# An RWKV layer and a mixture of experts on one core: the setup and the tile pipeline reordered, and ScalarE storing the units' rows through its own transfer queue

## The chip, the cores and the metric

One core of a Trainium2 chip runs the whole program. The metric is the device time of one execution in microseconds, lower is better. PE is TensorE (the matrix engine), DVE is VectorE, ACT is ScalarE, POOL is GpSimd, and SP is SyncE, which in this kernel only issues transfers and waits.

## The reference, cut to what matters

```
x = x + layernorm(attn(layernorm(x)))        # x: 8 x 1024 x 128, f32
x = x + layernorm(ffn(layernorm(x)))

attn: xx = shift(x) - x;  xk, xv, xr, xg = x + xx * maa_*        # 128 channels, 16 heads of 8
      r, k, v = xr @ Wr.T, xk @ Wk.T, xv @ Wv.T;  g = gelu(xg @ Wg.T)
      per head, in chunks:  y = (r k * Wmat) v + r state * wb ;  state = ws * state + (k * wk) v
      out = (groupnorm(y) * ln_w + ln_b) * g @ Wo.T
ffn:  shared = gelu_tanh(x @ Wfc_s + bfc_s) @ Wproj_s + bproj_s  # 128 -> 512 -> 128
      gate = top 2 of 8 of softmax(x @ Wr), scaled to sum to 1
      routed = sum over e of gate_e * (gelu_tanh(x @ Wfc[e] + bfc[e]) @ Wproj[e] + bproj[e])
      out = shared + routed
```

## The kernel before

**Tiles and slots.** The 8192 tokens are 16 tiles of 512 (TILES). The kernel is a software pipeline written out by hand: a counter z runs over 361 slots, and every engine walks the same slots in its own program, doing in slot z what the tables at the top of the file give it. `tile_at(z, stage)` gives the tile t for which z = 16 t + stage, so a new tile enters each 16 slots, and the `Z_*` constants say in which slot of its life a tile has each step. Nothing but semaphores ties the engines together: an engine does its slots in order, and what waits holds back all that stands behind it on that engine. A slot takes 2.0 to 2.6 us.

**A tile's life.** Statistics of x on DVE (`a_stats`, Z_STATS), the reciprocal root on POOL (`a_rstd`), the shift on DVE (`nmr`), normalization on ACT (`a_xn`), its f16 low half on DVE (`a_xl`), two transposes by DMA issued by SP (`a_xT`), projections to r, k, v on PE (`a_prj`, slots 8 to 11) evicted by ACT (`a_ev`), the gate g on PE and ACT (`a_g`, slot 12, with the exact gelu, whose table ACT must load, and load back for the tanh gelu). Then POOL scales r and k (`a_kr`: kend and rpow, slot 13) and builds the outer products k v of two heads at a time (`a_kv`, 8 of them, Z_KV + p, into 3 rotating buffers). PE multiplies each by the head's 128 x 128 decay matrix (`a_toep`, slots 15 to 22, line 1225), and DVE multiplies by r and sums (`a_prod`, slots 16 to 23: one product, two reductions). Then y (slot 24), group norm, gate, Wo, residual, second layernorm (up to slot 40), a transpose (41), router logits on PE (44), top 2 on DVE (`route`, `place`, 45 and 47), and the scatter of the tile's rows to its experts' rows in HBM by POOL's indirect transfers (`scatter`, from Z_SCAT = 54, four slots).

**Groups and units.** Tiles are taken in groups of 2, 3, 4, 4, 2 and 1. When a group's last tile is placed, DVE builds a small table of which expert each block of 128 rows has (`blocks`, in the slot of `place`). The feed-forward work is in 60 units of 512 rows: 16 shared ones (S, one for each tile, its first layer in slots 44 to 47) and 44 routed ones (X) of four blocks each. A unit takes 4 slots for its first layer (`fc`, 4 parts, two PSUM banks in turn, so part j waits for the gelu of part j - 2) and 4 for its second (`proj`); ACT has a gelu per part (`gelu`), and evicts the result in the unit's slot 8 (`evict`, to yw, two buffers). In its slot 9 SP stores it (`y_store`: one transfer for S, four for X, their rows looked up from the table). SP also loads routed rows ahead, by a DMA transpose per block (`x_load`, three buffers xX, two units ahead), fills the row tensors with zeros (`fill`), loads the shared result (`c_acc`) and stores the output tiles (`f_store`). The first routed unit stands in slot 80. When a group's units are all stored, POOL gathers each tile's two rows per token (`gather`, 8 indirect transfers), DVE combines, ACT squares (`f_sq`), POOL takes the root (`f_rs`), DVE writes ob (`f_out`), and SP stores it.

**Weights of the experts.** Nine sets (one shared, eight routed) are prepared while the first tiles run, set i from slot PREP0 + PREP_STEP i = 4 + 6 i. SP loads it (`w_load`), POOL subtracts the last row from all 128 (`w_sub`), then SP loads the bias into that last row (`w_bias`, one slot later), ACT makes the f16 high half (`w_fc_hi`) and the projection (`w_proj`), and POOL makes the low half (`w_low`). The first routed unit waits for all nine.

**Setup.** Before the slots ACT computes 16 decay tables (`toep`, 128 x 128 each), then evicts the transposed weights; DVE centres V, mixes the weights with the maa vectors (`wm`), centres the bias rows and Wo. SP issues all seven remaining loads of x.

Of the kernel before, what the change touches and what calls it, by code (L numbers as in the profile page):

```python
# [13 lines left out]
H, N = 16, 8  # L14
# [4 lines left out]
E = 8  # L19
# [81 lines left out]
for k, n in enumerate(X_NO):  # L101
    g = UNITS[n][1]
    z = 16 * LAST[g] + Z_SCAT + 5
# [50 lines left out]
def build(nc, x, maa_k, maa_v, maa_r, maa_g, decay, faaaa, wr, wk, wv, wg, wo, ln_w, ln_b,  # L154
          wfc_s, bfc_s, wproj_s, bproj_s, w_router, wfc, bfc, wproj, bproj, out):
    ctx = ExitStack()
    with ctx:
# [49 lines left out]
        kv = [sb(f"kv{i}", [P, TOK]) for i in range(3)]  # L207
# [44 lines left out]
        def one_row(name, n, dt=F32):  # L252
# [35 lines left out]
            "wmix wa_ev late_t late_ev late_lo r_sub br_zero br_n br_hi "  # L288
# [57 lines left out]
        def _(sp):  # L346
# [11 lines left out]
            sp.dma_start(xd[:, 0, Q:2 * Q, :], xv[:, 0, Q:2 * Q, :]).then_inc(s["x_in1"], 16)  # L358
            sp.dma_start(wrt[:, :], w_router).then_inc(s["rest_in"], 16)
# [8 lines left out]
            def w_load(i):  # L368

                e = E if i == 0 else i - 1  # L370
                if i >= 2:
                    sp.wait_ge(s["w_lo"], i - 1)
                    sp.wait_ge(s["w_pr"], J * (i - 1))
                sp.dma_start(w_fc[i % 2], wfc[e] if e < E else wfc_s).then_inc(s[f"w_in{i % 2}"], 16)
                src = wfc[e] if e < E else wfc_s
                sp.dma_start(w_last[i % 2][:, :], src[C - 1:C, :].rearrange("a c -> (a c)").partition_broadcast(P))\
                  .then_inc(s[f"w_in{i % 2}"], 16)
                src = wproj[e] if e < E else wproj_s
                sp.dma_start(w_pr[i % 2].rearrange("p (j c) -> p j c", c=C), src.rearrange("(j p) c -> p j c", p=P))\
                  .then_inc(s[f"w_in{i % 2}"], 16)  # L380

            def w_bias(i):
                e = E if i == 0 else i - 1
                sp.wait_ge(s["w_sub"], i + 1)
                sp.dma_start(w_fc[i % 2][P - 1:P, :], bfc[e:e + 1, :] if e < E else bfc_s.rearrange("(a c) -> a c", a=1))\
                  .then_inc(s[f"w_row{i % 2}"], 16)

# [6 lines left out]
            rows = [sp.alloc_register(f"row{i}") for i in range(2 * BLK)]  # L394

            def row_regs(g, i, half):
                mine = rows[BLK * half:BLK * half + BLK]
                sp.load(mine, table(g)[:, i, 1, :])
                return [sp.snap(r, min_val=0, max_val=ROWS[g] - P) for r in mine]
# [20 lines left out]
            def x_load(k, b):  # L420
                n = X_NO[k]
                g, i = UNITS[n][1:]
                if b == 0:
# [5 lines left out]
                    blocks_at[k] = row_regs(g, i, 0)  # L429
# [4 lines left out]
            def y_store(n):  # L434
                if UNITS[n][0] == "S":
                    sp.wait_ge(s["y_ev"], n + 1)
                    sp.dma_start(shared_of[UNITS[n][1]], yw[n % 2][:, :]).then_inc(s[f"y_st{n % 2}"], 16)
                    return
                g, i = UNITS[n][1:]
                vs = row_regs(g, i, 1)  # L440
                sp.wait_ge(s["y_ev"], n + 1)
                for b, v in enumerate(vs):
                    sp.dma_start(rows_of[g][bass.ds(v, P), :], yw[n % 2][:, qs(b)]).then_inc(s[f"y_st{n % 2}"], 16)  # L443
# [1044 lines left out]
```

## Time and profile before

| | us |
|---|---|
| median of 3 runs | 909.76 (903.91 to 909.98) |
| the profiled execution | 905.93 |
| its span, first to last instruction | 904.2 |
| PE busy | 741.6 |
| DVE, POOL, ACT busy | 583.2, 531.1, 432.9 |
| mean granted TensorE clock | 0.941 of full |

A time beside an engine is the sum of its instructions' durations. SP's are issues of transfers, not counted as busy. The profiled execution is one of its own, 3.8 us under the median of the three.

### The profile page before, as it was taken

Reading aid. Unit: us, or ns where it says so; the run is one execution under the profiler, and the core shown is the slowest. Engines: PE = TensorE matmul, PEld = TensorE weight load, DVE = VectorE, ACT = ScalarE, POOL = GpSimd, SP = SyncE. Lnnn points to the kernel's source line nnn. Section 1 sums busy time; section 2 is a strip of 40 time slices with the busy share of each in tenths; the row PEclk is TensorE's granted clock in tenths of the full one; section 3 lists DMA queues with packets and bytes.
Section 4 is the critical chain, followed back from the end, with each engine's and each line's share of the span. In section 5 each row is a group of like instructions: output and inputs, shape, how many; then the busy total and the mean of one; then the engine's idle time right before and its main releaser. Section 6 shows DMA issues by size and latency. Waiting matters only on the chain.

```text
span 904.2 us, 20902 instructions
## 1 busy us (share of the span) xinstructions
PE 741.6 (82%) x6172; PEld 606.6 (67%) x6172; DVE 583.2 (64%) x1782; ACT 432.9 (48%) x1063; POOL 531.1 (59%) x594
## 2 busy tenths in 40 slices
PE   1375675779998999979899999899999999978830
PEld 1143363549787886859697888787878888867720
DVE  2486897888777696959787678678886331102221
ACT  3545656255555455454555545554554544433410
POOL 4266466456555558585465666766557475174653
PEclk9989798879999999989999999999999999999975
DMA  6634445144552437262523535353335454354631
GB/s 188 187 96 159 109 134 180 30 151 130 162 148 84 147 98 207 67 191 74 156 70 108 137 95 130 74 132 91 96 90 146 139 141 107 92 130 103 157 109 44
DMA packets 168638, 110.56 MB, mean 122 GB/s; under 512 B 95939, under 2 KB 140107, under 8 KB 168534
## 3 DMA queue, kind: packets, MB, share of 16 engines
q1 hardware_dynamic: 160342, 92.43, 35.6%
q0 software_dynamic: 8192, 16.79, 7.0%
q8 instruction: 59, 0.97, 0.5%
q14 instruction: 45, 0.37, 0.1%
HBM read 24.22 MB, written 65.01 MB: 99 GB/s over the span
## 4 chain that ended last, share of the span: by engine, by line
PE 55%; DVE 16%; issue 8%; SPq 7%; POOL 5%; ACT 4%; DMA 3%; POOLq 0%; DVEq 0%; ACTq 0%
PE bank L1225 54%; POOL yg L617 3%; SPq L431 3%; DVE prod L905 2%; DVE y L915 2%; DMA yg<-in_L_ffn_bfc 2%; SPq L443 1%; DMA xX<-rows 1%; POOL rows L600 1%; DVE y L948 1%; DVE gsq L937 1%; ACT ob L751 1%; DVE y L914 1%; PE bank L1274 1%; DVE acum L1012 1%
## 5 line engine op out<-in xcount | busy, mean ns | idle before, releaser
L1225 PE MATMUL bank<-wexp,hid 128*128 (+1 forms) x1920 | 262.5, 280 | 1.8 <-ACT yw L744 1.1
L1225 PEld LDWEIGHTS bank<-wexp,hid 128*128 128x128 f32 x1920 | 242.9, 193 | 12.7 <-issue 4.1
L738 ACT ACTIVATE hid<-bank 128x512 f32<-128x512 f32 x240 | 141.2, 595 | 188.9 <-PE bank L1225 184.4
L1225 PE MATMUL bank<-kv,toep 128*128 128x256 f32 x512 | 145.4, 411 | 27.6 <-DVE prod L905 15.3
L1225 PE MATMUL bank<-xX,wexp 128*128 128x128 f16 x2112 | 153.1, 221 | 11.1 <-DMA xX<-rows 9.4
L617 POOL DMA_INDIRECT yg<-rows,slots x128 | 124.7, 975 | 44.5 <-issue 36.4
L600 POOL DMA_INDIRECT rows<-xhl,slots x128 | 126.7, 990 | 37.0 <-issue 36.1
L1225 PEld LDWEIGHTS bank<-xX,wexp 128*128 x2112 | 127.0, 98 | 24.2 <-issue 13.5
L576 POOL TENSOR_TENSOR kv<-rkv 128x512 f32<-128x512 f32 x128 | 135.3, 1073 | 12.4 <-PE bank L1225 12.4
L1225 PEld LDWEIGHTS bank<-kv,toep 128*128 128x128 f32 x512 | 93.9, 202 | 45.9 <-issue 27.9
L905 DVE TENSOR_TENSOR prod<-bank,rkv 128x512 f32<-128x512 f32 x128 | 87.0, 680 | 9.0 <-PE bank L1225 6.9
L914 DVE TENSOR_REDUCE y<-prod 128x32 f32<-128x256 f32 x128 | 79.1, 618 | 5.8 <-DVE prod L905 0.5
L915 DVE TENSOR_REDUCE y<-prod 128x32 f32<-128x256 f32 x128 | 77.7, 607 | 0.0
L1096 DVE SCALAR_TENSOR_TENSOR acc<-yg,gk,acc 128x128 f32<-128x128 f32 x128 | 35.0, 345 | 57.7 <-DMA acc<-shared 38.8
L1225 PE MATMUL bank<-xTt,wexp 128*128 128x512 f16 x192 | 54.9, 396 | 18.0 <-ACT hid L738 12.5
L1225 PE MATMUL bank<-wa_lo,xta 128*128 128x384 f16 x128 | 44.8, 350 | 30.2 <-DMA xta<-xha 21.8
L1225 PE MATMUL bank<-wa_hi,xta 128*128 128x384 f16 x256 | 67.2, 347 | 0.0
L1104 DVE SCALAR_TENSOR_TENSOR ob<-acc,frs,xres 128x128 f32<-128x128 f32 x64 | 18.2, 346 | 70.3 <-POOL frs L538 70.3
L661 ACT ACTIVATE rkv<-bank 128x384 f32<-128x384 f32 x64 | 30.9, 488 | 54.5 <-PE bank L1225 54.3
L744 ACT ACTIVATE yw<-bank 128x512 f32<-128x512 f32 x60 | 35.8, 597 | 39.2 <-PE bank L1225 38.7
L536 POOL TENSOR_SCALAR ave<-amv 128x4 f32<-128x4 f32 x16 | 3.1, 192 | 76.3 <-DVE amv L864 76.0
L926 DVE TENSOR_REDUCE v<-sq 128x64 f32<-128x512 f32 x16 | 11.0, 686 | 47.3 <-ACT sq L702 43.5
(184 smaller groups left out, 1085.9 us busy)
## 6 DMA issues: line engine op xcount, KB each, us to landing
rows<-zeros SPq DMA_DIRECT2D x140, 256.0 KB, 3.6
rows<-yw SPq DMA_DIRECT2D x176, 64.0 KB
shared<-yw SPq DMA_DIRECT2D x16, 256.0 KB
acc<-shared SPq DMA_DIRECT2D x16, 256.0 KB
out<-ob SPq DMA_DIRECT2D x16, 256.0 KB
xres<-in_L_attn_x SPq DMA_DIRECT2D x7, 512.0 KB, 7.3
xX<-rows SPq DMA_TRANSPOSE x176
yg<-in_L_ffn_Wfc SPq DMA_DIRECT2D x8, 256.0 KB, 2.6
```

The costliest lines, as they stand in the source:

```text
L431: sp.dma_start_transpose(dst[:, b], rows_of[g][bass.ds(blocks_at[k][b], P), :].bitcast(F16))\
L576: pool.tensor_tensor(kv[n % 3][:, :].rearrange("p (f n m) -> p f n m", n=N, m=N), k.unsqueeze(3).to_broadcast([P, 2 * Q, N, N]), v.unsquee ...
L600: pool.indirect_dma_start(out=rows_of[g].bitcast(F16), out_offset=bass.IndirectOffsetOnAxis(ap=slots[:, 2 * Q * u + i:2 * Q * u + i + 1], ...
L617: pool.indirect_dma_start(out=yg[u % 2][:, P * i:P * (i + 1)], out_offset=None, in_=rows_of[g], in_offset=bass.IndirectOffsetOnAxis(ap=slo ...
L661: return act.activation(o, i, ACT.Copy, scale=scale)
L738: act.activation(hid[:, n % 2, j, :], bkF[j % 2][:, :], ACT.Gelu_apprx_tanh, scale=FC_DESCALE)\
L744: act.activation(yw[n % 2][:, :], bkP[:, :], ACT.Copy, scale=PROJ_DESCALE).then_inc(s["y_ev"], 1)
L905: dve.tensor_tensor(prod[n % 2][:, :].rearrange("p (f n m) -> p f n m", n=N, m=N), bkT[n % 2][:, :].rearrange("p (f n m) -> p f n m", n=N, ...
L914: dve.tensor_reduce(y4[:, 2 * p], p5[:, 0], AX.X, ALU.add)
L915: dve.tensor_reduce(y4[:, 2 * p + 1], p5[:, 1], AX.X, ALU.add).then_inc(s["a_red"], 1)
L1096: dve.scalar_tensor_tensor(out=a, in0=yg[u % 2][:, (Q * k + q) * P:(Q * k + q + 1) * P], scalar=gk[:, 2 * Q * u + Q * k + q:2 * Q * u + Q ...
L1225: return pe.matmul(o, lhsT, rhs, start=start, stop=stop, **k)
```

## The change

- **Order of the pipeline.** The steps from the statistics to the edge copy come up to nine slots earlier (Z_STATS 0 to -7, Z_RSTD 1 to -4, Z_NMR 2 to 0, Z_XN 3 to 1, Z_XL 4 to 3, Z_XT 5 to 4, Z_EDGE 7 to 6). The outer products are made in slots 14, 14, 15, 15, 16, 17, 18, 19 in place of 14 to 21, with five kv buffers in place of three. Z_XL2 goes from 40 to 41, the block table gets a slot of its own (Z_BLOCKS = 49, was 47), the scatter starts at 52 in place of 54. From this the loads of routed rows, the fills and the last gathers and outputs move by up to ten slots. The units keep their slots.
- **Experts' weights.** Slots 10 + 8 i in place of 4 + 6 i. SP loads the bias row four slots before the subtraction, after waiting for the weights' landing, and the subtraction leaves the last row out. ACT does the projection before the high half.
- **Setup.** ACT evicts the transposed weights before the decay tables; the tables are made in three parts, four of the heads in slot 1 ahead of the weights' high half, the rest behind it. DVE makes the first tile's shift before it mixes the weights, and centres bias rows and Wo after the weights' low half. The triangular mask comes in two halves. PE waits for each thing where it is used. SP loads the first expert's weights before the router's, and batch b of x in slot 32 b - 20 (its tiles are 2 b and 2 b + 1).
- **The stores.** ACT issues the units' stores, at the head of the unit's slot 9, in place of SP.

```diff
-Z_STATS, Z_RSTD, Z_NMR, Z_XN, Z_XL, Z_XT, Z_EDGE, Z_PRJ, Z_G = 0, 1, 2, 3, 4, 5, 7, 8, 12
-Z_KR, Z_RT, Z_KVM, Z_ST, Z_INT, Z_KV, Z_TOEP, Z_RS, Z_Y = 13, 14, 15, 16, 17, 14, 15, 16, 24
+Z_STATS, Z_RSTD, Z_NMR, Z_XN, Z_XL, Z_XT, Z_EDGE, Z_PRJ, Z_G = -7, -4, 0, 1, 3, 4, 6, 8, 12
+Z_KR, Z_RT, Z_KVM, Z_ST, Z_INT, Z_TOEP, Z_RS, Z_Y = 13, 14, 15, 16, 17, 15, 16, 24
+Z_KV = (14, 14, 15, 15, 16, 17, 18, 19)
...
-Z_XST, Z_XRS, Z_XN2, Z_XL2, Z_XT2, Z_LG, Z_ROUTE, Z_RANK, Z_PLACE = 36, 37, 38, 40, 41, 44, 45, 46, 47
-Z_SCAT = 54
-PREP0, PREP_STEP = 4, 6
+Z_XST, Z_XRS, Z_XN2, Z_XL2, Z_XT2, Z_LG, Z_ROUTE, Z_RANK, Z_PLACE = 36, 37, 38, 41, 41, 44, 45, 46, 47
+Z_BLOCKS, Z_SCAT = 49, 52
+PREP0, PREP_STEP = 10, 8
...
             def w_bias(i):
...
-                sp.wait_ge(s["w_sub"], i + 1)
+                sp.wait_ge(s[f"w_in{i % 2}"], 48 * (i // 2 + 1))
...
-            w_load(0)
-            w_load(1)
-            for b in range(1, B):
-                sp.dma_start(xd[:, b, :, :], xv[:, b, :, :]).then_inc(s[f"x_in{b + 1}"], 16)
             for z in SLOTS:
+                for b in range(1, B):
+                    if z == 32 * b - 20:
+                        sp.dma_start(xd[:, b, :, :], xv[:, b, :, :]).then_inc(s[f"x_in{b + 1}"], 16)
...
-                for n in STORE_AT.get(z, ()):
-                    y_store(n)
+                if z == Z_XT:
+                    w_load(1)
                 for i in range(EXP):
-                    if z == PREP0 + PREP_STEP * i + 1:
+                    if z == PREP0 + PREP_STEP * i - 4:
                         w_bias(i)
-                    if z == PREP0 + PREP_STEP * i + 5 and i + 2 < EXP:
+                    if z == PREP0 + PREP_STEP * i + 8 and i + 2 < EXP:
                         w_load(i + 2)
...
@@ GpSimd
-                past(pool, "a_toep", n - 2)
+                past(pool, "a_toep", n - KB + 1)
...
@@ ScalarE
+            rows = [act.alloc_register(f"to{i}") for i in range(BLK)]
+
+            def y_store(n):
+                if UNITS[n][0] == "S":
+                    act.wait_ge(s["y_ev"], n + 1)
+                    act.dma_start(shared_of[UNITS[n][1]], yw[n % 2][:, :]).then_inc(s[f"y_st{n % 2}"], 16)
+                    return
+                g, i = UNITS[n][1:]
+                act.wait_ge(s["t_n"], NT * (g + 1))
+                act.load(rows, table(g)[:, i, 1, :])
+                act.wait_ge(s["y_ev"], n + 1)
+                for b, r in enumerate(rows):
+                    v = act.snap(r, min_val=0, max_val=ROWS[g] - P)
+                    act.dma_start(rows_of[g][bass.ds(v, P), :], yw[n % 2][:, qs(b)]).then_inc(s[f"y_st{n % 2}"], 16)
...
             act.activation(dexp[:, 0:1], dcol[:, 0:1], ACT.Exp).then_inc(s["set_a"], 1)
+            act.wait_ge(s["setup_t"], 1)
+            copy(pcol[:, :], bkP[:, 0:NB]).then_inc(s["setup_ev"], 1)
+            for i in (V_, R_, K_, G_):
+                act.wait_ge(s["setup_t"], 5)
+                copy(wst[:, i, :], (bkA, bkB, bkC, bkT0)[i][:, 0:C]).then_inc(s["setup_ev"], 1)
...
                 for n in EVICT_AT.get(z, ()):
                     evict(n)
+                for n in STORE_AT.get(z, ()):
+                    y_store(n)
...
                 if z == Z_XN:
+                    decays(range(HP // 2))
                     act.wait_ge(s["wmix"], 2)
                     copy(wa_hi[:, :, :, :], wm, W_SCALE).then_inc(s["wa_ev"], 1)
+                    decays(range(HP // 2, H))
...
@@ VectorE
                 u = tile_at(z, Z_PLACE)
                 if u is not None:
                     place(u)
-                    if u in LAST:
-                        blocks(LAST.index(u))
+                u = tile_at(z, Z_BLOCKS)
+                if u in LAST:
+                    blocks(LAST.index(u))
...
@@ TensorE
-            pe.wait_ge(s["set_a"], 4)
-            pe.wait_ge(s["setup_ev"], 6)
             for z in SLOTS:
                 for n, j in FC_AT.get(z, ()):
                     fc(n, j)
                 if z == Z_PRJ:
-                    pe.wait_ge(s["late_lo"], 4)
+                    pe.wait_ge(s["setup_ev"], 5)
+                    pe.wait_ge(s["wa_low"], 1)
```

## Rows read from the trace of the kernel before

**Rows 1.** The page, part 1: busy time of each engine, share, instructions
```profile
PE 741.6 (82%) x6172; PEld 606.6 (67%) x6172; DVE 583.2 (64%) x1782; ACT 432.9 (48%) x1063; POOL 531.1 (59%) x594
```

**Rows 2.** Table by stage: length, then busy time of each engine, clock, DMA
```profile
33.00:115.00 82.00, 52.04 (x226) 31.34 (x224) 57.69 (x148) 47.93 (x152) 48.06 (x45) 0.85 0.43 128
115.00:201.00 86.00, 59.92 (x328) 43.22 (x329) 72.63 (x205) 40.81 (x104) 49.71 (x54) 0.84 0.37 123
...
500.00:700.00 200.00, 192.40 (x1701) 162.29 (x1700) 154.23 (x473) 103.52 (x231) 132.72 (x143) 0.99 0.42 111
...
768.00:865.00 97.00, 85.92 (x856) 74.49 (x854) 19.41 (x71) 36.66 (x98) 51.75 (x59) 0.96 0.48 125
865.00:904.20 39.20, 2.12 (x17) 1.68 (x15) 8.20 (x30) 4.43 (x25) 16.83 (x20) 0.56 0.22 61
```

**Rows 3.** Timeline of setup: start, duration, engine, what, idle before
```profile
8.00 1.12 PE L1231 MATMUL bank<-ident,hid 128*128 128x128 f32 x4
...
11.82 4.76 ACT L788 ACTIVATE toep<-hid,lwb 128x128 f32<-128x128 f32 x16
11.84 13.12 SPq L460 DMA_DIRECT2D xres<-in_L_attn_x  x7
...
16.54 0.74 ACT L661 ACTIVATE hid<-bank 128x128 f32<-128x128 f32 x4
...
20.50 0.69 DVE L1129 TENSOR_TENSOR hid<-hid 128x512 f32<-128x512 f32 x1
...
25.79 1.65 ACT L667 ACTIVATE xn<-xres,anm,ars 128x128 f32<-128x128 f32 x4 [8.26 <-DVE anm L868]
...
28.85 2.61 SPq L407 DMA_TRANSPOSE xta<-xha  x2
...
32.69 0.48 PE L1225 MATMUL bank<-wa_lo,xta 128*128 128x384 f16 x1 [21.79 <-DMA xta<-xha]
```

**Rows 4.** Who waited for whom: us in total, times, longest
```profile
ACT wexp L661 <- DMA yg<-in_L_ffn_bfc: 26.5, 7, 7.4
...
PE bank L1225 <- ACT hid L738: 12.5, 10, 1.6
PE bank L1225 <- POOL kend L562: 12.4, 4, 5.6
...
PE bank L1225 <- DMA xX<-rows: 9.4, 5, 4.8
...
PE bank L1225 <- DVE tbl L1083: 8.0, 4, 2.7
...
PE bank L1225 <- ACT rkv L661: 5.0, 2, 4.2
```

**Rows 5.** ScalarE's timeline in slots 12 and 13 of a steady round
```profile
236.62 1.09 ACT L738 ACTIVATE hid<-bank 128x512 f32<-128x512 f32 x2
```

**Rows 6.** PE's timeline there: third and fourth part of the shared unit
```profile
237.27 0.82 PE L1225 MATMUL bank<-xTt,wexp 128*128 128x512 f16 x3 [1.21 <-ACT hid L738]
...
239.39 0.81 PE L1225 MATMUL bank<-xTt,wexp 128*128 128x512 f16 x3
```

**Rows 7.** SP's store by line: ns min/median/max, and the table load
```profile
L443 SPq DMA_DIRECT2D rows<-yw x176: 332/333/1800, 229.7 to 877.0; - x176
...
L398 SPq TENSOR_LOAD <-tbl x88: 294/306/1051, 191.2 to 874.8; - x88
```

**Rows 8.** VectorE's timeline: first and last of a block table's 12 operations
```profile
279.81 0.15 DVE L1058 TENSOR_SCALAR cnt_i<-bank 1x8 int32<-1x8 f32 x1 [0.65 <-PE bank L1225]
...
282.43 0.18 DVE L1083 SCALAR_TENSOR_TENSOR tbl<-exf,rof 1x32 int32<-1x32 f32 x1
```

**Rows 9.** Timelines at the end: last eviction, its store, the last tile's gather
```profile
867.16 0.60 ACT L744 ACTIVATE yw<-bank 128x512 f32<-128x512 f32 x1 [0.27 <-PE bank L1225]
...
875.42 1.88 SPq L443 DMA_DIRECT2D rows<-yw  x4
...
878.77 1.05 POOL L617 DMA_INDIRECT yg<-rows,slots  x1 [5.62 <-DMA rows<-yw]
```

More of the change, by code:

```diff
@@ L206, in build @@
         rkv = sb("rkv", [P, 3, TOK])
-        kv = [sb(f"kv{i}", [P, TOK]) for i in range(3)]
+        KB = 5
+        kv = [sb(f"kv{i}", [P, TOK]) for i in range(KB)]
         prod = [sb(f"prod{i}", [P, TOK]) for i in range(2)]
@@ L392, in fill, with row_regs @@
                   .then_inc(s[f"zfill{g}"], 16)
[L394 to L399, printed above, removed]
+            rows = [sp.alloc_register(f"row{i}") for i in range(BLK)]
+            def row_regs(g, i):
+                sp.load(rows, table(g)[:, i, 1, :])
+                return [sp.snap(r, min_val=0, max_val=ROWS[g] - P) for r in rows]
             def a_xT(t):
@@ L620, in gather @@
                             ap=slots[:, 2 * Q * u + i:2 * Q * u + i + 1], axis=0)).then_inc(s[f"c_in{u % 2}"], 16)
+            a_rstd(0)
             for z in SLOTS:
                 t = tile_at(z, Z_RSTD)
-                if t is not None:
+                if t:
                     a_rstd(t)
@@ L649, in _ @@
                     gather(u, part)
-                if z == 1:
-                    pool.wait_ge(s["toep_e"], H)
-                    pool.affine_select(out=toep[:, :, :], in_=toep[:, :, :], compare_op=ALU.is_ge, fill=0.0,
-                                       base=-1, pattern=[[0, H], [1, P]], channel_multiplier=-1)\
+                if z in (2, 3):
+                    half = slice((z - 2) * HP, (z - 1) * HP)
+                    pool.wait_ge(s["toep_e"], half.stop)
+                    pool.affine_select(out=toep[:, half, :], in_=toep[:, half, :], compare_op=ALU.is_ge, fill=0.0,
+                                       base=-1, pattern=[[0, HP], [1, P]], channel_multiplier=-1)\
                         .then_inc(s["toep_m"], 1)
+                if z == 5:
+                    pool.wait_ge(s["rest_in"], 16 * 2)
+                    pool.tensor_tensor(wrt[:, :], wrt[:, :], wrtb[:, :], ALU.subtract).then_inc(s["r_sub"], 1)
         @block.scalar
@@ L1155, in _ @@
                 t = tile_at(z, Z_NMR)
-                if t is not None:
+                if t:
                     nmr(anm, amv, ars, "a_rs", "a_nmr", t)
@@ L1167, in _ @@
                                              op0=ALU.mult, op1=ALU.subtract).then_inc(s["late_lo"], 1)
-                    dve.wait_ge(s["toep_m"], 1)
-                    for h in range(H):
-                        dve.scalar_tensor_tensor(out=toep[:, h, :], in0=ident[:, :], scalar=lwb[:, H + h:H + h + 1],
-                                                 in1=toep[:, h, :], op0=ALU.mult, op1=ALU.add)\
-                           .then_inc(s["toep_d"], 1)
                 u = tile_at(z, Z_X1)
@@ L1181, in _ @@
                     nmr(xnm, xmv, xrs, "b_xrs", "b_nmr", u)
-                u = tile_at(z, Z_XL2)
-                if u is not None:
-                    b_xl(u)
                 u = tile_at(z, Z_ROUTE)
@@ L1448, in _ @@
                     b_ynT(u)
+                if z == Z_O:
+                    pe.wait_ge(s["late_lo"], 3)
                 u = tile_at(z, Z_O)
```

135 lines of the change are left out of this document (68 added, 67 removed).

## Prediction, made before the changed kernel was run

> **What bounds the kernel now.** I read the page's busy times first, then the table by stage, then the waits, and last the timelines of the places where PE stands still. The page [rows 1] has PE busy for 741.6 of 904.2 us, more than any other engine, so time can come only from the 162.6 us in which PE does nothing, or be lost by adding to them. The table by stage [rows 2] says where they lie. In the steady part PE works 192.4 of 200 us: each engine there may lose much and nothing is seen, unless it makes PE wait. The ramp (PE first projects at 32.69 us [rows 3], the first routed unit starts near 201 us) has 30.0 idle us of 82 and 26.1 of 86. Ahead of the ramp PE stands for nearly the whole setup. The last feed-forward stage has 11.1 of 97, and after 865 us PE has 2.1 us of work in 39: the last unit's rows are stored, gathered, combined, normalized and written out. So there are four places: setup, ramp, steady part, end. The edits touch all four.
>
> **Setup.** PE has the weights transposed at 8.00 + 1.12 = 9.12 us and then nothing to do for over 20 us. ScalarE first computes 16 decay tables, 4.76 us, and evicts the four weights behind them (0.74 us together); VectorE then works on the weights until 20.50 + 0.69 = 21.19, on bias rows and Wo until 25.6, and only then is the first tile's shift made that ScalarE's normalization waits for (8.26 us idle) [rows 3]. After the change the evictions end at 9.12 + 0.74 = 9.9. The weights took 21.19 - 17.28 = 3.9 us from the evictions' end, so they are mixed at 13.8. The shift comes before them, near 11.2. Normalization (1.65 + 0.63) can run from about 11.9 to 14.2 and VectorE's low half to 15.0. From the transposes' issue to PE's first matmul it was 32.69 - 28.85 = 3.84 us, which gives 18.9. The other branch, four decay tables at 0.3 and the weights' high and low halves (1.04 and 1.23, which follow on in that timeline), ends at 17.7 and is covered. PE starts **13.8 us earlier**. The seven loads of x hold SP's queue for 13.12 us before. They are spread now, 1.9 us at a time, each 13 slots ahead of its reader: nothing on the path while SP has slack, up to 1.9 us each in the ramp if not.
>
> **Ramp.** The first tile's outer products wait 5.6 us more because GpSimd stands in line behind an expert's low half, which waits for ScalarE, which waits for a bias row's DMA. ScalarE waited 26.5 us for such rows, and through it PE 4.2 us at once [rows 4]. In the new order the bias row is loaded before the subtraction, four slots ahead (SP's new wait for the weights' landing comes four slots, some 9 us, after their issue; the tile transposes behind it in SP's queue are held only if that landing takes longer), and the first expert's low half stands behind the first tile's GpSimd work. That is -5.6 and -4.2. Of the other 46 us idle in the ramp I can name no owner that the edits remove for certain: the weights' preparation lasts longer now (to slot 78 in place of 54, two slots before the first routed unit needs it), and VectorE is busy 72.6 of the 86 us [rows 2], which is a floor of its own. I take -4, between +4 (the last expert is late by two slots of the ramp, 168 us / 72 slots = 2.3 us each) and -16 (a third of the rest). Sum for the ramp: **-14**, range -6 to -26.
>
> **Steady part.** Two things help and two hurt.
> Five kv buffers in place of three, an earlier scatter and products bunched into fewer slots take GpSimd's late starts away: PE's waits for kend are 12.4 us in four, 5.6 of them counted above. **-6.8**.
> The block table is built two slots later (Z_BLOCKS, 47 to 49), but the second Toeplitz product of tile t still waits for it, and stands in slot 16t + 16, while VectorE now reaches the table in slot 16t + 17, behind that tile's first product. PE already waits 8.0 us in four for the table [rows 4]. The table takes 282.43 + 0.18 - 279.81 = 2.8 us [rows 8]. Now state and product and two reductions (about 1.1 and 1.9 us in the same timeline) come first, less what was behind the table before: some 3.5 us more in each. One of the four lies in the ramp, so **+10.5** for three; 0 if VectorE has got ahead, 14 if all four count.
> The third is ScalarE's new work. SP's store costs 0.333 us of issue for each of four blocks, with register work between them 1.88 in all [rows 7, 9], and a table load of 0.3: 2.2 us, near 2.4 with its wait. ScalarE's own price for it is not in this trace. Below it could be 0 (the issue overlaps with the running activation; a gain is excluded there, since nobody waits for that store), above 4 x 1.18, what SP paid for a store right among transposes. I take SP's, the nearest row. In 11 rounds such a store stands in slot 13 of 16, between the shared unit's first two gelus. There ScalarE has just loaded its table twice and PE waits for it already, 1.21 us at a time [rows 5, 6], part of 12.5 us in ten [rows 4]. The second gelu ends near 237.7 before; with the store near 240.3, and PE's fourth layer-one block, which needs it and began at 239.39, starts about 1.0 us late. 11 x 1.0 = **+11**, range 0 to 30. The other routed store of a round stands in slot 9, between evictions that leave 1.6 us and a further slot of room: nothing.
> The page "DMA: Bandwidth & Descriptors" of the Trainium skill, section "Anatomy of one DMA", puts the sequencer's dispatch at about 50 ns; four would be 0.2 us and the +11 vanish, the sum then 11 us lower. The trace's 0.333 us for SP's issue differs from it, and I go by the row.
> Sum for the steady part: **+14.7**.
>
> **End.** In the last feed-forward stage PE waits 9.4 us for xX in five [rows 4]: SP has four transposes of 1.2 us and a store of 1.9 for each unit, and is late. Without the stores it should keep up, **-8.4** (a first short wait may stay); 0 if it then waits for an output tile in their place. After the last eviction (867.16 + 0.60) the store waited in SP's queue behind an output tile until 875.42, and the gather began at 878.77, 3.35 after the store's start [rows 9]. ScalarE can store at once, near 868.3, so the gather begins near 871.7: **-7.1**. The eight gathers and what follows are unchanged. The same skill page, section "Issuing engines are not separate DMA queues", says that several issuing engines save only the sequencer's time. I count nothing for bandwidth here, and the rule would leave this term as it is, since it is a place in a queue that is gained.
>
> **Sum.** -13.8 - 14 + 14.7 - 8.4 - 7.1 = -28.6 us, against the profiled execution's own 905.93 (span 904.2): 877.3. The median of the runs is 909.76, 3.8 above it. Taken from there: **881**. About 1% (9 us) is what a measurement can tell from no change here; the three runs alone lie 6 us apart.
>
> **Rivals.**
> (a) ScalarE's store is free or overlapped, and the table is no later. Both losses go: -28.6 - 21.5 = -50, 860. For it: ScalarE is busy only 103.5 of 200 us in the steady part [rows 2]. Against: that it is the last one in just that slot. 0.22.
> (b) Slower. ScalarE's issue is held up by SP's transposes, so a store takes 4.7 + 0.3 = 5 us. SP's longest took 1.80 for one block [rows 7]. Slot 13 then costs 1.0 + 2.6 = 3.6, slot 9 overruns its room by some 1.1, together 11 x 4.7 = 52 in place of 11, and each of some 15 units in the last stage about 1.0: +15. -28.6 + 41 + 15 = +27, 937. It turns from gain to loss where ScalarE's store passes about 3.7 us. Against: SP's typical 0.333, beside the same transposes. 0.08.
> (c) The ramp gives nothing back: what PE gains at setup it waits for later, because VectorE (72.6 of 86) or the last expert's weights hold the first routed unit at its old time. Then -13.8 and the ramp's -14 go, and -0.8 stays: 909, no change. For it: the preparation now ends two slots before its reader. Against: VectorE's own work starts as much earlier as PE's. 0.12.
> (d) The forecast as summed, with its terms off by their bounds: 868 to 895. 0.58.
>
> **How the numbers follow.** The likeliest is (d), 881. Its own range is 868 to 895. To hold 8 in 10 the whole must take in most of (a) and a part of (c): 858 to 902. Faster by over 1% (below 900.7): nearly all of (d) and (a), 0.80. Within 1%: (c), and a weak end of (d), 0.12. Slower: 0.08, (b).
>
> **What would show it.** PE's first projection near 19 us. No wait of ScalarE for a bias row, and kend gone from PE's waits. PE's waits for the table about 18 us in four in place of 8.0. ScalarE's stores in slot 13 with PE's waits for hid at 2 us each; if these stay at 1.2, the +11 was wrong and (a) holds. xX gone from PE's waits, and some 4 us from the last eviction to its gather. The prediction fails if the first routed unit does not start near 173 us, or if PE's waits in the steady part exceed 50 us.

## The result and the profile after

The changed kernel is slower. Its median is 922.26 us (916.89 to 926.58, four runs) against 907.35 for the kernel before in four runs on the same chip: ratio 1.0164, 95% interval 1.0089 to 1.0239. Forecast were 881 us and a range of 858 to 902. The profiled execution took 916.89 us; its span is 915.2, 11.0 above that of before. It is the fastest of the four, 5.4 us under their median, so the stages below add up to 11.0 us, where the medians differ by 14.9.

Part 1 of the page after answers to [rows 1]:

```profile
PE 745.6 (81%) x6172; PEld 611.2 (67%) x6172; DVE 634.5 (69%) x1782; ACT 432.7 (47%) x1063; POOL 534.2 (58%) x595
```

One number stands out. VectorE has the same 1782 instructions and is busy 51.3 us longer (583.2 before). The prediction has no step that makes VectorE's instructions longer.

The stages are cut at four events that both traces have: the first eviction of a projection of tile 0; the first gelu of the first routed unit; the first gelu of the unit of slot 304; the start of the last unit's eviction. Times in us:

| | before | after | change | forecast |
|---|---|---|---|---|
| start to first projection evicted | 36.9 | 20.7 | -16.2 | -13.8 |
| ramp, to the first routed unit | 166.4 | 169.3 | +2.9 | -14 |
| steady part, to slot 304 | 565.1 | 601.8 | +36.7 | +14.7 |
| to the last eviction | 98.7 | 95.4 | -3.3 | -8.4 |
| end | 37.0 | 28.0 | -9.0 | -7.1 |

The table by stage, after: length, then busy time of PE, PEld, DVE, ACT and POOL (instructions), the granted clock, the DMA share and GB/s. The first row is the ramp, the second the steady part:

```profile
20.70:190.00 169.30, 108.42 (x567) 74.53 (x564) 151.59 (x368) 90.58 (x259) 101.32 (x106) 0.87 0.46 140
190.00:791.80 601.80, 544.72 (x4724) 458.13 (x4725) 448.95 (x1297) 291.87 (x655) 357.98 (x384) 0.97 0.45 119
```

The same view of before, cut at the same events (the stages of [rows 2] are cut elsewhere):

```profile
36.90:203.30 166.40, 110.57 (x561) 74.96 (x562) 129.40 (x347) 86.13 (x243) 95.23 (x98) 0.85 0.40 126
203.30:768.40 565.10, 536.28 (x4724) 451.62 (x4723) 408.79 (x1296) 289.55 (x646) 354.39 (x384) 0.99 0.43 121
```

In the ramp VectorE is busy 151.6 of 169.3 us after, 129.4 of 166.4 before: it is now busy for 90% of the stage. In the steady part PE has the same 4724 matmuls. It stands for 601.8 - 544.7 = 57.1 us in place of 28.8, and works 8.4 us longer on them at a clock of 0.97 in place of 0.99. VectorE has 40 us more there in the same instructions (one more in 1297).

PE's waits in the steady part, after: who waited for whom, us in total, times, longest:

```profile
PE bank L1247 <- DVE tbl L1102: 16.8, 3, 6.5
PE bank L1247 <- ACT hid L735: 8.7, 8, 1.2
PE bank L1247 <- DVE slots L1053: 8.2, 4, 2.7
PE bank L1247 <- DVE asg L1023: 6.1, 3, 4.5
PE bank L1247 <- POOL kend L554: 5.8, 3, 2.7
PE bank L1247 <- DVE pos L1042: 5.7, 2, 3.3
PE bank L1340 <- DVE y L967: 3.7, 2, 2.4
```

And before, in the same stretch (in [rows 4] the waits are of the whole span):

```profile
PE bank L1225 <- ACT hid L738: 10.9, 9, 1.2
PE bank L1225 <- POOL kend L562: 6.8, 3, 3.6
PE bank L1225 <- DVE tbl L1083: 5.2, 3, 2.4
...
PE bank L1225 <- DVE slots L1034: 1.3, 1, 1.3
...
PE bank L1225 <- DVE pos L1023: 0.8, 1, 0.8
PE bank L1225 <- DVE asg L1004: 0.4, 1, 0.4
```

Two groups grew most: the table by 11.6 us, and asg, pos and slots, three small results of VectorE's routing, by 17.5 together. Waits for y, of which before has none there, add 3.7. The table's was forecast; the others were not.

**Where VectorE's time went.** Its timeline after, from the top 2 of a tile (start, duration, what):

```profile
352.08 0.16 DVE L1009 FIND_INDEX8 tix<-top,bank 128x8 uint32<-128x8 f32 x1
352.16 7.17 DVE L1012 TENSOR_TENSOR dl<-top 128x4 f32<-128x4 f32 x1
359.25 0.17 DVE L1014 CAST tif<-tix 128x32 f32<-128x32 uint32 x1
```

and GpSimd's in the same stretch:

```profile
352.13 1.06 POOL L554 TENSOR_TENSOR kend<-rkv,wend 128x512 f32<-128x512 f32 x1
353.14 1.06 POOL L554 TENSOR_TENSOR rpow<-rkv,wpow 128x512 f32<-128x512 f32 x1
354.14 5.16 POOL L568 TENSOR_TENSOR kv<-rkv 128x512 f32<-128x512 f32 x5
```

A subtraction of 4 columns, whose median is 0.15 us, lasts 7.17: it began 0.03 us after GpSimd's kend and ended within 0.03 us of the last of GpSimd's seven products (354.14 + 5.16 = 359.30). Elsewhere VectorE gets through once for each product of GpSimd. In the group norm, its operations of 0.23 us go at GpSimd's pace as soon as that starts at 260.47:

```profile
260.48 0.23 DVE L959 TENSOR_TENSOR gtm<-gsq,gve 128x64 f32<-128x64 f32 x1
260.74 0.95 DVE L961 SCALAR_TENSOR_TENSOR grs<-gtm,grs 128x64 f32<-128x64 f32 x1
261.73 0.97 DVE L956 SCALAR_TENSOR_TENSOR gsq<-grs 128x64 f32<-128x64 f32 x1
262.73 0.99 DVE L959 TENSOR_TENSOR gtm<-gsq,gve 128x64 f32<-128x64 f32 x1
```

I counted, in each trace, the VectorE instructions that lasted over 1.8 times the median of their line and form and over 0.5 us above it, and summed what lay above the medians, here called the **excess**. Before it is 41.1 us in 27 instructions, after 92.6 in 82. The 51.5 us between them match the 51.3 by which VectorE's busy time grew. Before has the same pattern with shorter runs of GpSimd, five products in place of seven or eight: its longest hold is 6.32 us in place of 0.69. VectorE, and GpSimd beside it:

```profile
147.99 6.32 DVE L948 TENSOR_TENSOR y<-y,grs 128x512 f32<-128x512 f32 x1
```

```profile
147.66 0.95 POOL L600 DMA_INDIRECT rows<-xhl,slots  x1 [0.30 <-issue]
148.64 1.06 POOL L562 TENSOR_TENSOR kend<-rkv,wend 128x512 f32<-128x512 f32 x1
149.64 1.05 POOL L562 TENSOR_TENSOR rpow<-rkv,wpow 128x512 f32<-128x512 f32 x1
150.65 3.10 POOL L576 TENSOR_TENSOR kv<-rkv 128x512 f32<-128x512 f32 x3
```

The long holds catch the eye, but they are not the bulk. In each of the two traces five instructions last over 2 us; they make up 25.7 us of the excess before and 32.0 after. The other 45.3 of the 51.5 us are holds of about one product each, 77 in place of 22, and 28 of the 77 are the group norm's three small operations. Which operations are held shows too. Among VectorE's instructions that began inside a run of GpSimd's products, y, with two inputs in SBUF, was held five times of five after, and the group norm's three 26 times of 27. Of 38 of its reductions, 7 of its products prod (one input in PSUM) and 12 residual additions (the same), none was. Before, 84 reductions and 40 such products began beside GpSimd's runs. In the new order VectorE meets those runs with its small operations more often.

**What it does to PE.** At 628 us the held instruction is one of four on line 1123, ahead of the tile's ranks in VectorE's order:

```profile
628.05 9.82 DVE L1123 SCALAR_TENSOR_TENSOR ob<-acc,frs,xres 128x128 f32<-128x128 f32 x4
637.80 0.16 DVE L1039 TENSOR_SCALAR gk<-th 128x4 f32<-128x4 f32 x1
```

PE's timeline there, with its idle time in brackets:

```profile
638.17 0.19 PE L1247 MATMUL bank<-acum,ones 128*128 128x8 f16 x1 [3.26 <-DVE pos L1042]
...
646.12 2.05 PE L1247 MATMUL bank<-kv,toep 128*128 128x256 f32 x4 [4.13 <-DVE tbl L1102]
```

The table by stage around it, in the columns given above:

```profile
628.00:636.00 8.00, 6.30 (x46) 4.62 (x44) 8.00 (x4) 3.15 (x6) 7.76 (x8) 1.00 0.12 30
636.00:643.00 7.00, 3.81 (x22) 3.19 (x22) 6.72 (x18) 1.19 (x2) 1.46 (x2) 0.59 0.24 77
643.00:652.00 9.00, 5.88 (x33) 5.54 (x34) 4.60 (x15) 3.42 (x13) 0.70 (x2) 0.56 0.10 29
652.00:660.00 8.00, 8.00 (x80) 7.66 (x78) 6.29 (x20) 2.31 (x4) 4.68 (x5) 1.00 0.36 51
```

PE waits, then waits again for the table, and from the first stall until 652 the granted clock is 0.59 and 0.56, near 0.5, the lower level of 1.2 GHz, with 1.00 (2.4 GHz) on both sides. Four Toeplitz matmuls take 2.05 us there and 1.03 at 269.74, at full clock. In the steady part PE ran some 41 us at the lower level after and 13.6 before, and each such stretch of after began in or right behind a stall. PE worked for 27.5 us of those 41, and for 11.8 of the 13.6; half the difference is 7.9 of the 8.4 us of longer work.

### The profile page after: what moved, and what is told of

The parts are those of the page before. It is cut to its first block, busy times and chain, and to the rows that moved or that the text cites. A ratio compares the mean times of both kernels' runs of the same rounds, so it can differ in the third digit from the quotient of the medians.

```text
span 915.2 us, 20869 instructions
## 1 busy us (share of the span) xinstructions
PE 745.6 (81%) x6172; PEld 611.2 (67%) x6172; DVE 634.5 (69%) x1782; ACT 432.7 (47%) x1063; POOL 534.2 (58%) x595
## 4 chain that ended last, share of the span: by engine, by line
PE 51%; DVE 28%; issue 9%; POOL 7%; ACT 2%; ACTq 1%; DMA 1%; SPq 0%; POOLq 0%; DVEq 0%
PE bank L1247 50%; POOL yg L609 6%; DVE prod L924 2%; DVE y L934 2%; DVE ob L1123 2%; DVE dl L1012 2%; DVE gtm L959 1%; DVE grs L961 1%; DVE gk L1039 1%; DVE gsq L956 1%; ACTq L756 1%; DVE oh L1018 1%; DVE acc L1115 1%; DVE state L914 1%; DVE y L933 1%
## 5 line engine op out<-in xcount | busy, mean ns | idle before, releaser
L609 POOL DMA_INDIRECT yg<-rows,slots x128 | 126.7, 990 | 55.0 <-issue 35.5
L568 POOL TENSOR_TENSOR kv<-rkv 128x512 f32<-128x512 f32 x128 | 137.4, 1095 | 22.4 <-PE bank L1247 22.2
L592 POOL DMA_INDIRECT rows<-xhl,slots x128 | 128.6, 1005 | 35.2 <-issue 35.2
L1123 DVE SCALAR_TENSOR_TENSOR ob<-acc,frs,xres 128x128 f32<-128x128 f32 x64 | 30.3, 535 | 57.7 <-POOL frs L529 57.7
L527 POOL TENSOR_SCALAR ove<-oss 128x4 f32<-128x4 f32 x16 | 3.1, 193 | 111.4 <-ACT zT L712 111.4
L1247 PE MATMUL bank<-wa_hi,xta 128*128 128x384 f16 x256 | 65.1, 337 | 0.0
L1247 PE MATMUL bank<-wexp,onesr 64*128 x176 | 40.0, 227 | 0.0
```

What stands on the lines that cost most here:

```text
L568: pool.tensor_tensor(kv[n % KB][:, :].rearrange("p (f n m) -> p f n m", n=N, m=N), k.unsqueeze(3).to_broadcast([P, 2 * Q, N, N]), v.unsque ...
L592: pool.indirect_dma_start(out=rows_of[g].bitcast(F16), out_offset=bass.IndirectOffsetOnAxis(ap=slots[:, 2 * Q * u + i:2 * Q * u + i + 1], ...
L609: pool.indirect_dma_start(out=yg[u % 2][:, P * i:P * (i + 1)], out_offset=None, in_=rows_of[g], in_offset=bass.IndirectOffsetOnAxis(ap=slo ...
L1123: dve.scalar_tensor_tensor(out=ob[u % 2][:, qs(q)], in0=acc[u % 2][:, qs(q)], scalar=frs[:, q:q + 1], in1=chunk_of(xres, u, q), op0=ALU.mu ...
L1247: return pe.matmul(o, lhsT, rhs, start=start, stop=stop, **k)
```

## The experiments

Three theories stood at the start. **L**: VectorE's small operations, above all those with two inputs in SBUF, are held while GpSimd runs its own products without a gap, and the change made those runs longer. **T**: the block table behind VectorE's first product costs PE a wait for each group. **S**: ScalarE's stores delay the gelus. The three edits were first undone one at a time in the changed kernel (e1 to e3), then two together (e4), then made alone in the kernel before (e5, e6). Ratios are to the kernel before in runs on the same chip.

**e1_kv3.** The products' slots and buffers as before:

```diff
-Z_KV = (14, 14, 15, 15, 16, 17, 18, 19)
+Z_KV = (14, 15, 16, 17, 18, 19, 20, 21)
...
-        KB = 5
+        KB = 3
```

> The changed kernel with three kv buffers and the old slots 14 to 21 for the outer products; all else as changed. Theory L (GpSimd's unbroken run of kend, rpow and five kv products, 7.2 us in the changed kernel, shuts out VectorE's small operations that read two SBUF inputs): the run falls to 5 operations, VectorE's busy time from 634 to about 585-595 us, PE's waits for VectorE's y, slots, asg and pos from 39 us to below 20, and the time from 922 to about 903-912. Theory T (the block table's new slot is the whole loss) and theory S (ScalarE's stores): VectorE's busy time and the total time stay within 5 us of 922, and the time may rise, since GpSimd makes its products later.

902.35 us, ratio 0.9961 (0.9929 to 0.9993): 2.0% of the ratio comes back, as theory L had it. The excess falls from 92.6 to 69.0 us, the steady part from 601.8 to 589.3. VectorE's busy time falls to 610.9 us, not to the expected 585 to 595: the excess is still 27.9 us above that of before (62 short holds in place of 22), and this rest belongs to other parts of the change than the products' slots and buffers.

**e2_blk47.** The block table in its old slot, ahead of the first product:

```diff
-Z_BLOCKS, Z_SCAT = 49, 52
+Z_BLOCKS, Z_SCAT = 47, 52
```

> The changed kernel with the block table back in slot 47, right behind the placement. Theory T: PE's waits for the table fall from 24.0 us in four to about 8 us, and the time by 12 to 16, to 906-910. Theory L: the table's wait falls likewise, but VectorE stays busy for about 630 us, and the time stays above 910, since part of the wait was VectorE being late. Theory S: no change beyond 5 us.

907.97 us, ratio 1.0034 (1.0004 to 1.0064): 1.3% comes back. PE's waits for the table in the whole span fall from 24.0 us in four to 9.2 in three; the excess stays, 96.9. The time met T's range, VectorE's busy time (637.7) L's. So the table is a second cause beside the holds.

**e3_store_sp.** The units' stores issued by SP again, in the changed kernel.

```diff
@@ SyncE
+                for n in STORE_AT.get(z, ()):
+                    y_store(n)
@@ ScalarE
-                for n in STORE_AT.get(z, ()):
-                    y_store(n)
```

> The changed kernel with the units' stores issued by SP again, where they stood before. Theory S (the stores cost ScalarE and so PE 11 us or more in the steady part): PE's waits for hid and yw fall, the steady part shortens by 11 us or more, the end lengthens by 7 to 9 and the last stage by up to 8, so about 917-927 in all. Theories L and T: the steady part stays as it is, and the time rises by 7 to 15 us, to 929-937.

929.93 us, ratio 1.0255 (1.0196 to 1.0314), where the changed kernel has 1.0164; the intervals overlap, and the stages decide. The steady part has 597.2 us in place of 601.8, the last feed-forward stage 107.5 in place of 95.4, the end 30.9 in place of 28.0. In the last stage PE's waits for hid are 11.0 us in three, the longest 6.6; with ScalarE's stores they are 2.8 in two. ScalarE's stores help there, and cost 4.6 us in the steady part between these two executions. The changed kernel's is the fastest of its four, so the cost may be more. The excess is 72.3 us with SP's stores, 92.6 with ScalarE's.

**e4_kv3_blk47.** e1 and e2 together.

> Both reversals of the first two together: three kv buffers with the old slots, and the table in slot 47. Theories L and T together: VectorE's busy time about 585-595 us, PE's wait for the table about 8 us, the routed part from the first routed unit to slot 304 about 565-570 us as in the kernel before, and the time 885-898: faster than the kernel before by about 2%. If only one of the two matters, the time is that of the better of the first two runs.

888.19 us, ratio 0.9784 (0.9724 to 0.9845). 3.8% of the ratio comes back, and 2.0 and 1.3 add up to 3.3. These two edits turn the gain into a loss. VectorE's busy time, 614.3 us, and the steady part, 580.4, stayed above what was expected (585 to 595, 565 to 570).

**e5_before_kv5.** Five buffers and the new slots of the products, alone, in the kernel before:

```diff
-        kv = [sb(f"kv{i}", [P, TOK]) for i in range(3)]
+        KB = 5
+        kv = [sb(f"kv{i}", [P, TOK]) for i in range(KB)]
...
-                past(pool, "a_toep", n - 2)
+                past(pool, "a_toep", n - KB + 1)
```

(and Z_KV as in the change.)

> The kernel before with one part of the change alone: five kv buffers and the products' new slots 14, 14, 15, 15, 16, 17, 18, 19. Theory L (an unbroken run of GpSimd's two-input operations shuts out VectorE's small two-input operations, and five buffers make that run longer): VectorE's busy time rises by 10 to 30 us from 583, PE's waits for VectorE's results rise, and the time by 5 to 20, to 911-925. The prediction's term (GpSimd's late starts go away, VectorE untouched): VectorE's busy time unchanged, kend gone from PE's waits, and the time 4 to 8 us lower, 897-902.

933.46 us, ratio 1.0281 (1.0216 to 1.0345), more than theory L expected. The excess goes from 41.1 to 73.5 us. GpSimd's timeline, with kend, rpow and five products in one run:

```profile
152.94 1.06 POOL L563 TENSOR_TENSOR kend<-rkv,wend 128x512 f32<-128x512 f32 x1
153.95 1.05 POOL L563 TENSOR_TENSOR rpow<-rkv,wpow 128x512 f32<-128x512 f32 x1
154.95 5.15 POOL L577 TENSOR_TENSOR kv<-rkv 128x512 f32<-128x512 f32 x5
```

VectorE's there. The held instruction, 0.22 us three rows up, ends at 160.19; GpSimd's run at 160.10:

```profile
151.51 0.22 DVE L941 TENSOR_TENSOR gtm<-gsq,gve 128x64 f32<-128x64 f32 x1
...
152.29 7.90 DVE L941 TENSOR_TENSOR gtm<-gsq,gve 128x64 f32<-128x64 f32 x1
```

What it was meant to save it did save: PE's waits for kend fall from 12.4 us to 7.8. But its waits for slots rise to 14.2 in five, and those for prod to 18.4 in fifteen (15.3 in twelve before).

**e6_before_actstore.** ScalarE's stores alone, in the kernel before; the diff is e3's, the other way round.

> The kernel before with the stores alone moved to ScalarE. The prediction's terms: last stage -8.4, end -7.1, steady part +11: about -5 in all, 900. Theory that the stores cost PE nothing, since ScalarE issues them within its idle time: steady part within 3 us of before, last stage and end 12 to 18 us shorter, 888-893. Theory S (the stores cost more than they give): 905 or more.

900.2 us, ratio 0.9936 (0.99 to 0.9971): a small gain. The last stage gives 7.2 us, the end 3.5, and the steady part takes 9.8 back. (The profiled execution is 4.4 us above the median, so the 9.8 may be too high by as much.) Not through hid, which S named: PE's waits for it are 9.3 us in ten, 12.5 before. The excess rose to 51.9 and PE's waits for y to 17.1 in eight (12.8 in three). In e3 the excess fell by 20.3 us when the stores left ScalarE, so both kernels show more holds with ScalarE's stores. How a store on ScalarE brings that about I did not find.

**e7_gate_kv3.** e4 with two more waits on GpSimd. kend waits until VectorE has gone past the normalized y of the tile before, the third product until it has gone past the routing of the tile before that one:

```diff
             def a_kr(t):
                 pool.wait_ge(s["a_ev"], Q * (t + 1))
+                past(pool, "g_yn", t)
...
+                if p == 2:
+                    past(pool, "r_n", NR * (t - 1))
                 past(pool, "a_toep", n - KB + 1)
```

> The changed kernel with three kv buffers, old product slots, the table in slot 47, and two added waits of GpSimd: kend and rpow of tile t wait until VectorE has normalized y of tile t-1, the third product waits until VectorE has placed tile t-2. No work is taken away or moved between engines. Theory L: VectorE's small operations run at their own 0.2 us, its busy time falls from 614 to below 590, the steady part from 580 towards 565, the time from 888 to 870-883. If VectorE's long operations have another cause than GpSimd's run, its busy time stays above 605 and the added waits make the time equal or longer, 888-900.

879.97 us, ratio 0.9707 (0.9659 to 0.9755), its interval overlapping e4's by 0.003. Waits were added to GpSimd and nothing was taken away, and the excess fell from 73.6 to 48.0 us, the steady part from 580.4 to 572.0. GpSimd's timeline shows the gap that the second wait makes in the run, and what it waited for:

```profile
596.44 1.06 POOL L555 TENSOR_TENSOR kend<-rkv,wend 128x512 f32<-128x512 f32 x1
597.44 1.05 POOL L555 TENSOR_TENSOR rpow<-rkv,wpow 128x512 f32<-128x512 f32 x1
598.45 2.09 POOL L571 TENSOR_TENSOR kv<-rkv 128x512 f32<-128x512 f32 x2
602.00 1.07 POOL L571 TENSOR_TENSOR kv<-rkv 128x512 f32<-128x512 f32 x1 [1.46 <-DVE slots L1056]
```

**e8_gate_kv5.** The same waits with the change's five buffers and slots, the table in slot 47.

> The same two waits of GpSimd in the changed kernel with its five buffers and new product slots, the table in slot 47. Theory L: it is not the buffers but what GpSimd's run meets on VectorE that costs; with the waits VectorE's busy time falls from about 635 to below 600 and the time from 908 to 870-888, near the run with three buffers. If the buffers themselves cost (another cause), the time stays above 900.

893.03 us, ratio 0.9847 (0.98 to 0.9893). Against e2, the same kernel without the two waits, the ratio falls by 1.9% with intervals apart, the excess from 96.9 to 45.9 us. This is the strongest evidence that the holds cost time: waits alone were added, on an engine whose work stayed the same. The time is 13 us slower than e7, and slower than was expected. PE waits 19.7 us for the table and 9.1 for state in eleven (14.0 and 1.6 in e7). The excess, nearly e7's 48.0, misleads here, because it is taken over a kernel's own medians and one of these has moved. The update of state by line, in e8 and in e7 (ns: shortest, median, longest):

```profile
L917 DVE SCALAR_TENSOR_TENSOR state<-state,wl,kvm x40: 334/1037/1235, 37.1 to 662.4; 128x128 f32<-128x128 f32 x40
L917 DVE SCALAR_TENSOR_TENSOR state<-state,wl,kvm x40: 333/352/1232, 37.0 to 649.2; 128x128 f32<-128x128 f32 x40
```

In e8 the held length is the common one. Over the medians that each operation has in the kernel before, the excess is 75.0 us in e8 and 51.6 in e7 (100.0 in e2), and VectorE is busy 619.7 us in e8, 600.0 in e7.

**e9_gate_early.** e7, and PE's second Toeplitz product waits for the first of the table's twelve operations in place of the last:

```diff
-                        past(pe, "t_n", NT * sum(u <= t - 2 for u in LAST))
+                        past(pe, "t_n", NT * sum(u <= t - 2 for u in LAST) - (NT - 1))
```

> The kernel of the gated run with three buffers (880), and one wait shortened: PE's second Toeplitz product waits only for the first of the block table's 12 operations, the one that reads the PSUM bank it is about to overwrite, in place of the last. Theory T (the table's length is on PE's path four times): the wait for the table falls from 14.0 us in four to below 6, and the time to 868-875. Rival: VectorE reaches the next product no earlier, so what PE no longer waits for the table it waits for VectorE's product, and the time stays at 877-882.

882.03 us, ratio 0.9704 (0.9643 to 0.9765), the same as e7. The wait for the table (14.0 us in four) is gone, and another has come for it, further along VectorE's order:

```profile
PE bank L1250 <- ACT hid L738: 16.3, 16, 1.8
PE bank L1250 <- DVE zz L976: 15.8, 7, 4.1
PE bank L1250 <- POOL kend L555: 14.2, 6, 6.2
```

In this kernel PE waited for VectorE, and the table was only where it showed.

**e10_before_blk49.** The table two slots later, alone, in the kernel before:

```diff
-                    if u in LAST:
-                        blocks(LAST.index(u))
+                u = tile_at(z, Z_PLACE + 2)
+                if u in LAST:
+                    blocks(LAST.index(u))
```

> The kernel before with the block table alone moved two slots later, behind VectorE's first product of the tile. Theory T and the prediction's term (+3.5 us in each of four, 10.5 to 14 in all): PE's wait for the table rises from 8.0 to about 18-24 us, the time by 8 to 16, to 915-923. Rival (in this kernel VectorE is early enough there): time within 3 us of before.

927.61 us, ratio 1.0217 (1.0162 to 1.0273), more than the 915 to 923 expected. PE's waits for the table:

```profile
PE bank L1226 <- DVE tbl L1083: 26.1, 4, 7.0
```

8.0 before [rows 4], so +18.1, 4.5 for each group. VectorE's busy time is unchanged (582.3), the excess 40.0: this cause is not L. The time rose by 20 us, the waits for the table by 18.

**e11_before_kb5.** Five buffers and the old slots, in the kernel before: e5 without its new Z_KV.

> The kernel before with five kv buffers alone, the products in their old slots 14 to 21. Theory L in the form that the buffers set the length of GpSimd's unbroken run: as slow as with the new slots, 925-935. Form 2, that the order on GpSimd sets it (in the old slots the root of the next tile, which waits for VectorE's statistics, stands after the third product and breaks the run): VectorE's busy time stays below 590 and the time within 5 us of 907.

905.83 us, ratio 0.9988 (0.995 to 1.0025), excess 41.1, as before to the tenth. The loss in e5 is the slots' and not the buffers'. With the old slots the tile's reciprocal root, which waits for VectorE's statistics, stands behind the third product in GpSimd's order and ends the run. The longest holds are 5.85 us here, 7.90 in e5.

**e12_kv2_blk47.** e4 with two kv buffers.

> The changed kernel with the table in slot 47, old product slots and only two kv buffers, so that GpSimd's run is at most four operations (three buffers gave 888, five with new slots 908). Theory L alone: VectorE's busy time below 610 and the time 875-888. Rival: with two buffers PE waits for its next product, kv and prod rise in PE's waits by 10 us or more, and the time is 890-910.

882.66 us, ratio 0.9721 (0.9669 to 0.9772). Fewer buffers do no harm: PE's waits for kv are 2.3 us in two, and the excess falls to 64.2. It is level with e7 and e9, the best that was measured.

## Why the prediction was wrong

The step that failed is the first term of the steady part: **"Five kv buffers in place of three, an earlier scatter and products bunched into fewer slots take GpSimd's late starts away", -6.8**. The products' length and their neighbours on GpSimd were costed, and nothing for VectorE, whose instructions were taken to last as in the trace before. The bunching makes GpSimd's run two or three products longer, and the longest holds on VectorE 7 to 9 us in place of about 6. Alone it costs 2.8% (e5), some 26 us; in the changed kernel 2.0% (e1), some 18 us. The other parts of the change were costed without holds too, and with the products' slots and buffers undone (e1, e4) the excess is still 28 to 33 us above that of before. The signs stood in the trace of before, in five VectorE instructions of 4 to 6 us whose medians are 0.16 to 0.69. I had read that trace by means and waits, never by one line's longest against its median. The page "SBUF — State Buffer" of the Trainium skill, section "Who interferes with whom", names a mechanism: VectorE and GpSimd share a pair of ports as an exclusive lock, and who issues second blocks. The timelines agree on which operations are held (y, with two inputs in SBUF, five times of five; reductions not once in 38). They show more than that rule says: the loser may stay blocked over a whole run of instructions.

Point by point, by its own steps:

- **Setup, -13.8.** Right: -16.2 by the first eviction. PE's first projection waited until 18.6, forecast 18.9, where [rows 3] has 32.69.
- **Ramp, -14.** Wrong: +2.9. ScalarE's waits for bias rows (26.5 us in seven [rows 4]) are gone, as forecast. PE got nothing for it. Its waits for kend in the ramp are 6.7 us in one, 5.6 before; for rkv 8.0 in five, 5.0 before; for the table 7.3, 2.7 before; for y 14.7 in four, 12.8 before. VectorE, busy 151.6 of 169.3 us, is the floor that rival (c) went by; of (c) the half came true, since the ramp's gain went and setup's stayed. Forecast for the first routed unit were 175.5 (near 173 by the prediction's own cut), and it came at 190.0. With both edits undone (e4) it starts at 183.7, with e7's waits at 179.7. So 10.3 of the 14.5 us went with the two causes and the holds that e7's waits remove, and 4.2 I can't place.
- **kend in the steady part.** Part of the failed step: 6.8 to 5.8 us.
- **Table, +10.5.** The mechanism was right and the wait well sized: +11.6 in the steady part, +16.0 in all. In time it was 1.3%, some 12 us, in the changed kernel (e2) and 20 us alone (e10). The term counted three groups of four and no clock: a stall of 6.09 us for the table ended at 458.48, and the clock from 453 to 464 was 0.54.
- **ScalarE's stores, +11.** Wrong. Their issue took 0.34 us in the median, as SP's, 1.0 to 1.45 in five cases, but PE's waits for hid went from 10.9 to 8.7 us in the steady part. The prediction had said that in this case rival (a) holds; but (a) also wanted the table no later, and had no holds. In the kernel before, the stores alone made the steady part 9.8 us longer (e6). That is near the +11 by luck, since PE's waits for hid fell there too. The 50 ns that the prediction quotes stand in the section "Anatomy of one DMA" of the Trainium skill's page "DMA: Bandwidth & Descriptors" for transfers that GpSimd issues. These are SP's and ScalarE's, and the traces have 0.333 and 0.34 us.
- **Last stage, -8.4, and end, -7.1.** PE's waits for xX went, as forecast, but the stage gave 3.3, with 3.5 us of waits for yw and 2.8 for hid in their place. The end gave 9.0: the last eviction started at 887.17, its store at 887.91, the gather at 891.24.
- **Clock.** No term had it. 8.4 us of longer work in the steady part.

Both signs by which the prediction said it would fail came: the first routed unit at 190.0, and PE idle for 57.1 us in the steady part.

In the profiles the forecast's -28.6 and the measured +11.0 differ by 39.6 us: 22.0 in the steady part, 16.9 in the ramp, 5.1 in the last stage, -2.4 at setup and -1.9 at the end. The slower side was among the rivals with 0.08, through ScalarE's stores (b), which was not what happened.

**Open.** What e6's steady part lost and through what. The 7 us by which e7's steady part (572.0) stays above that of before (565.1). How much of the 13 us between e8 and e7 the holds on state and the later table have each. And, in part, when VectorE gets through after each product of GpSimd and when only after the whole run. Many long holds begin ahead of kend, beside the last indirect transfer on GpSimd (152.29 in e5, where that instruction ran from 151.97 to 152.92). In the fourteen traces together 101 VectorE instructions of the kinds that are ever held begin beside such a transfer. Of the 50 that begin in its first 0.3 us none lasts over 2 us; of the 51 that begin later 45 do. That is 45 of all 67 such holds. No run took the transfer away from its place ahead of kend, and the other 22 have no such sign.

## What to carry to other kernels

Compare each line's longest instruction with its median before costing anything by means; a simple operation of many times its median is a wait that no list of waits shows. Between two kernels compare with the first one's medians, since a hold that has become the rule hides in its own (e8). Spread one engine's two-input work with gaps where the other engine's short chain needs to pass: two waits added to GpSimd gained 1.9% with bunched products (e2 to e8), and 0.8%, with intervals that overlap, without (e4 to e7). Put what PE will ask for soonest first in a nearly full engine's order, since a stall costs its own length and the clock behind it.

## What the runs showed of the hardware

- A small VectorE instruction that issues beside GpSimd's two-input products may last until one of them ends (0.95 to 0.99 us in place of 0.23) or until the whole run ends: 7.17 us in place of 0.15 beside seven, 9.03 in place of 0.35 beside eight. Most of these have two inputs in SBUF; one with a single input, gk on line 1039, was held too, 8.65 us in place of 0.16. In all fourteen traces, of VectorE's instructions that began inside such a run, none of 831 reductions, and none of 345 products and 428 residual additions with an input in PSUM, was held.
- A VectorE instruction of a kind that is held, beginning beside the last indirect transfer ahead of kend, lasted over 2 us in 45 cases of 51 from 0.3 us into that transfer on, and in none of 50 before.
- GpSimd's own instructions in these runs mostly kept their length: 1.06 us in the median, over 1.1 in 26 of 160 after and in 9 of 160 before.
- The trace books such a hold as busy time of the held instruction. VectorE's 583.2, 582.3, 618.6 and 634.5 us (before, e10, e5, after) are for the same 1782 instructions.
- PE's stalls went with stretches at half clock that began inside them and outlasted them: 6.8 us with a stall of 6.54, 10.2 with one of 6.09, 13.7 with two of 3.26 and 4.13. In them the same four matmuls took 2.04 us in place of 1.03.
- A store of four blocks from ScalarE's queue took 1.84 us of issue at the least, 1.96 in the median of the 44 and 3.16 at most; from SP's, in the kernel before, 1.87, 1.91 and 3.54.
